# Short variance and logit products placed one by one between the embedding products of an audio tower

### What is the reference?

```python
def _layernorm(x, axis=-1, eps=1e-05):
    m = jnp.mean(x, axis=axis, keepdims=True)
    v = jnp.var(x, axis=axis, keepdims=True)
    return (x - m) / jnp.sqrt(v + eps)

# tokens: x (64, 375, 128), padded; patches of P = 16 frames every S = 8
tokens = jnp.einsum('bnpd,edp->bne', patches, Wr) + b
# attention: 8 heads of 16, softmax over the 46 tokens of a clip
# router of the expert layer, 64 experts, K = 42 kept
logits = x @ router_w + router_b
probs = jax.nn.softmax(logits, axis=-1)
top_w, top_idx = jax.lax.top_k(probs, K)
top_w = jax.nn.softmax(top_w, axis=-1)
comb = jnp.zeros((N, E), x.dtype).at[jnp.arange(N)[:, None], top_idx].set(top_w)
h = jax.nn.gelu(jnp.einsum('td,edh->teh', xt, w1) + b1, approximate=False)
y = jnp.einsum('teh,ehd->ted', h, w2) + b2
out = jnp.einsum('ted,te->td', y, comb)

h = tok(x)
h = h + attn(_layernorm(h))
h = h + ffn(_layernorm(h))
```

### What does the change do?

The embedding routine takes a function `between` that is called after each of its three products with a slot number, 0 to 5 over the two taps of a position. In slots 0 to 3 it issues the variance products that are due at that position, one in each; in slots 0 to 2 the logit products, one in each. The group issues ahead of the position's transposes are taken out. The waits for the squares (variance) and for the normalized rows (logits) move with the first product of each, the signals with the last. The groups that are worked on after the mixed turns keep the old form.

```diff
--- before.py
+++ after.py
@@ -577,7 +577,7 @@
                                       ident[0:rows, 0:rows])
                 mm.then_inc(s_xt, 1)
 
-            def embed(g, f):
+            def embed(g, f, between):
 
                 r, s = f % STRIDE, f // STRIDE
                 hi = xT_hi[:, g % 2, r, CLIPS * s:CLIPS * s + GN]
@@ -589,16 +589,28 @@
                 if s == 0:
                     pe.wait_ge(s_xt_lo, g * XT_STEPS + r + 1)
                 o = ps[:, TOKEN_BANK, 0:GN]
-                pe.matmul(o, w_h, lo, start=(f == 0), stop=False)
-                pe.matmul(o, w_l, hi, start=False, stop=False)
-                mm = pe.matmul(o, w_h, hi, start=False, stop=(f == PATCH - 1))
+                pe.matmul(o, w_h, lo, start=(f == 0), stop=False, skip_group_check=True)
+                between(3 * s)
+                pe.matmul(o, w_l, hi, start=False, stop=False, skip_group_check=True)
+                between(3 * s + 1)
+                mm = pe.matmul(o, w_h, hi, start=False, stop=(f == PATCH - 1), skip_group_check=True)
                 if f == PATCH - 1:
                     mm.then_inc(s_tok, 1)
+                between(3 * s + 2)
 
             def centre(g, l, bank):
 
                 pe.matmul(ps[:, bank, 0:GN], centring[:, :], hT[:, g * GN:(g + 1) * GN],
                           start=True, stop=True).then_inc(l["xc"], 1)
+
+            def variance_of(n, l, bank, sq, a):
+
+                if a == 0:
+                    pe.wait_ge(l["sq"], n + 1)
+                mm = pe.matmul(ps[0:PN, bank, GN + 2 * a:GN + 2 * a + 1], sq[:, a * PN:(a + 1) * PN], ones_mean[:, 0:1],
+                               start=True, stop=True)
+                if a == GP - 1:
+                    mm.then_inc(l["var"], 1)
 
             def variance(n, l, bank, sq):
 
@@ -629,9 +641,20 @@
 
             def products(t, k):
 
+                def between(slot):
+
+                    for n in due(t, k, "variance"):
+                        if slot < GP:
+                            variance_of(n, l2, norm_bank(n), norm_buffers(n)[0], slot)
+                    if k == 1 and first_norm(t) is not None and slot < GP:
+                        variance_of(first_norm(t), ln, LN_BANK, sq, slot)
+                    for n in due(t, k, "logits"):
+                        if slot < RT:
+                            logits_of(n, slot)
+
                 g, r0 = embedded(t)
                 for f in (r0 + k, r0 + k + STRIDE):
-                    embed(g, f)
+                    embed(g, f, between)
 
             def unit(t, k):
 
@@ -765,6 +788,15 @@
 
                 spread(g, l2, norm_bank(g), norm_buffers(g)[1])
 
+            def logits_of(g, k):
+
+                if k == 0:
+                    pe.wait_ge(l2["xn"], g + 1)
+                out = ps[:, norm_bank(g), k * E:(k + 1) * E]
+                mm = pe.matmul(out, norm_buffers(g)[2][:, rt_cols[k]:rt_cols[k] + P], rw_sb[:, :], start=True, stop=True)
+                if k == RT - 1:
+                    mm.then_inc(r_s["lg"], 1)
+
             def logits(g):
 
                 pe.wait_ge(l2["xn"], g + 1)
@@ -797,12 +829,8 @@
                         values_in(t - 3)
                     if pos == 0 and first_norm(t) is not None:
                         first_centre(first_norm(t))
-                    for g in due(t, pos, "variance"):
-                        second_variance(g)
                     if pos == 1 and quad(t, 4) is not None:
                         flip(t - 4)
-                    if pos == 1 and first_norm(t) is not None:
-                        variance(first_norm(t), ln, LN_BANK, sq)
                     if pos == 2 and quad(t, 4) is not None:
                         weigh(t - 4)
                     if pos == 2 and quad(t, 3) is not None:
@@ -813,8 +841,6 @@
                         project_out(t - 4)
                     if pos == 3 and first_norm(t) is not None:
                         spread_halves(first_norm(t), ln, LN_BANK)
-                    for g in due(t, pos, "logits"):
-                        logits(g)
                     for g in due(t, pos, "combine"):
                         combine(g, t - 2)
                     for g in due(t, pos, "centre"):
```

### What did one profiled run look like?

One profiled execution on the slowest core, in us unless ns is written; L12 is line 12 of the kernel. 1 busy time (PEld: TensorE's weight loads), 2 busy tenths in 40 slices (PEclk: granted clock), 3 DMA queues, 4 the chain that ended last, 5 costly groups with the idle time before them and its releaser, 6 DMA issues.

```text
span 1243.8 us, 21849 instructions
## 1 busy us (share of the span) xinstructions
PE 1232.4 (99%) x6894; PEld 1045.9 (84%) x6894; DVE 1088.9 (88%) x1417; ACT 951.6 (77%) x1455; POOL 209.6 (17%) x266
## 2 busy tenths in 40 slices
PE   9999999999999999999999999999999999999998
PEld 8888888788888888888888888888888888888887
DVE  3467778999999999999999999999999999999997
ACT  3465566888888888888888888888888888888886
POOL 2345656111111100001111111111111111111110
PEclk9999999999999999999999999999999999999999
DMA  6222201433332333333333323333333333333331
GB/s 188 76 76 68 59 10 36 145 115 114 114 114 114 114 114 114 114 113 109 109 108 108 107 108 107 111 108 108 114 114 114 114 114 114 114 114 114 114 106 49
DMA packets 45665, 129.74 MB, mean 104 GB/s; under 512 B 4800, under 2 KB 30016, under 8 KB 37568
## 3 DMA queue, kind: packets, MB, share of 16 engines
q1 hardware_dynamic: 45632, 129.29, 31.6%
HBM read 127.01 MB, written 2.26 MB: 104 GB/s over the span
## 4 chain that ended last, share of the span: by engine, by line
PE 91%; DVE 3%; issue 2%; POOL 2%; ACT 1%; ACTq 0%; POOLq 0%
PE ps L875 14%; PE ps L873 14%; PE ps L874 13%; PE ps L853 13%; PE ps L854 13%; PE ps L852 13%; PE ps L548 1%; PE ps L576 1%; PE ps L710 1%; PE ps L592 1%; PE ps L594 1%; PE ps L593 1%; PE ps L698 1%; PE ps L607 1%; PE ps L600 1%
## 5 line engine op out<-in xcount | busy, mean ns | idle before, releaser
L1178 ACT ACTIVATE gbuf<-ps,b_col 128x512 f32<-128x512 f32 (+1 forms) x768 | 510.1, 665 | 187.2 <-PE ps L854 185.7
L1465 DVE TENSOR_TENSOR gbuf<-gbuf,cbuf 128x1024 f32<-128x1024 f32 (+1 forms) x384 | 453.8, 1183 | 74.2 <-ACT gbuf L1178 59.3
L1471 DVE TENSOR_TENSOR parts_lo<-gbuf,parts_hi 128x1024 fp32r<-128x1024 f32 (+1 forms) x384 | 475.6, 1239 | 0.6 <-ACT parts_hi L1202 0.4
L1186 ACT ACTIVATE parts_hi<-gbuf 128x896 fp32r<-128x896 f32 x376 | 381.9, 1016 | 0.2 <-DVE gbuf L1465 0.2
L873 PE MATMUL ps<-parts_lo,w_hi 128*128 128x512 f32 (+1 forms) x768 | 293.3, 382 | 0.7 <-DVE parts_lo L1471 0.7
L853 PE MATMUL ps<-x_hi,w_lo 128*128 128x512 f32 (+1 forms) x768 | 294.0, 383 | 0.0
L854 PE MATMUL ps<-x_hi,w_hi 128*128 128x512 f32 (+1 forms) x768 | 293.9, 383 | 0.0
L875 PE MATMUL ps<-parts_hi,w_hi 128*128 128x512 f32 (+1 forms) x768 | 293.9, 383 | 0.0
L852 PE MATMUL ps<-x_lo,w_hi 128*128 128x512 f32 (+1 forms) x768 | 293.1, 382 | 0.0
L874 PE MATMUL ps<-parts_hi,w_lo 128*128 128x512 f32 (+1 forms) x768 | 292.8, 381 | 0.0
L873 PEld LDWEIGHTS ps<-parts_lo,w_hi 128*128 128x128 f32 x768 | 144.3, 188 | 28.1 <-DVE parts_lo L1471 1.5
(11 more groups left out here) (149 smaller groups left out, 865.0 us busy)
## 6 DMA issues: line engine op xcount, KB each, us to landing
cbuf<-comb_scratch SPq DMA_DIRECT2D x62, 1472.0 KB, 6.4
w_raw<-in_L_ffn_w SPq DMA_DIRECT2D x128, 128.0 KB, 5.9
gbuf<-in_x SPq DMA_DIRECT2D x28, 256.0 KB
gbuf<-in_x SPq DMA_DIRECT2D x14, 224.0 KB
cbuf<-comb_scratch SPq DMA_DIRECT2D x4, 512.0 KB, 4.7
out_y<-cbuf SPq DMA_DIRECT2D x5, 256.0 KB, 2.2
W_raw<-in_L_tok_W SPq DMA_DIRECT2D x1, 1024.0 KB, 5.0
xn<-in_x SPq DMA_DIRECT2D x4, 256.0 KB
```

Source lines behind the costliest of these rows:

```text
L1178: act.activation(gbuf[:, gs, s:s + m], ps[:, up_bank(n, t), 0:m], ACT.Gelu, bias=b1_col[:, b, :]).then_inc(gelu_done, 1)
L1186: act.activation(g_hi[:, gs, s:s + n], gbuf[:, gs, s:s + n], ACT.Copy).then_inc(hi_done, 1)
L1465: dve.tensor_tensor(gbuf[:, gs, s:s + n], gbuf[:, gs, s:s + n], cbuf[:, cs, s:s + n], ALU.mult).then_inc(mul_done, 1)
L1471: dve.tensor_tensor(g_lo[:, gs, s:s + n], gbuf[:, gs, s:s + n], g_hi[:, gs, s:s + n].bitcast(F32), ALU.subtract).then_inc(lo_done, 1)
```

### How fast was the old version?

| quantity | value |
|---|---|
| median of 3 runs | 1245.98 us (1245.7 to 1246.68) |
| profiled execution, its own time | 1245.63 us |
| its span | 1243.8 us |
| granted TensorE clock | 1.0 of full speed |
| TensorE busy | 1232.4 us (99%), 6894 products |
| TensorE weight loads busy | 1045.9 us (84%) |
| VectorE busy | 1088.9 us (88%) |
| ScalarE busy | 951.6 us (77%) |
| GpSimd busy | 209.6 us (17%) |

### What was predicted before the run?

In the mixed turns TensorE's issue time plus a few waits for the normalization chain was taken as the bound; 1246 + 1.3 + 2.5 - 0.7 gave about 1249 us, predicted as 1249.0 us, range 1245.0 to 1253.0.

### Did it help?

The edit hardly moved the run time (+0.39%).

| quantity | before | after |
|---|---|---|
| median | 1245.84 us (6 runs) | 1250.49 us (6 runs, 1249.85 to 1252.81) |
| ratio, with its 95% interval | | 1.0039 [1.0029, 1.0049] |
| span of the profiled execution | 1243.8 us | 1248.8 us |
| TensorE busy | 1232.4 us | 1236.0 us |

The account below looks back on a forecast made before the run.

Parts of the forecast that it names:

- Bare weight loads: TensorE, mixed turns: each variance product between embedding products takes 0.175 us in place of 0.148 us, +1.3 us for 48.
- Late variance: Chain from variance to spreading product: variance ready about 1.1 us later, two or three of twelve groups paying fully, +2.5 us.
- Waits that embedding work would cover: TensorE, mixed turns: embedding work now covers waits for the squares and the normalized rows, -0.7 us.
- Logits at about zero: Logit products between embedding products: two 128-column weight loads bare before and after, so about zero cost.

### Why was the prediction right, and where its steps were not?

**The outcome.** The kernel is 4.65 us slower (ratio 1.0039, interval 1.0029 to 1.0049) mainly because the moved products deliver their results later and others wait for them. By the positions of the traces, the late variance adds 1.45 us at three spreads and the late logits 1.43 us at position 0 of four turns; weight loads that nothing covers add 1.58 us where the variance products stand (with these alone interleaved) and about 0.3 us where the logits stand. The forecast was 1249.0 us, slower, as the sum of 1.3 us for weight loads and 2.5 us for late variances, less 0.7 us for covered waits. The direction held and two of its mechanisms are there, but that the sum came so close is in part luck: the late variance was put about 1 us too high, the covered waits weren't there, and the late logits, about 2 us, were left out.

**The two halves.** With the variance products alone interleaved the kernel took 2.3 us more than before (ratio 1.0018), with the logit products alone also 2.3 us more (ratio 1.0021). Together that is the loss. By the positions the halves are 2.53 and 2.36 us, 0.41 us more than the 4.48 us of both together. The forecast put all of it on the variances.

**Bare weight loads: right.** The forecast said that a one-column product between long ones hides one of its two weight loads and lays bare that of the long product behind it: 0.175 us for a variance product in place of 0.148 us, 1.3 us over 48 of them. The trace shows 0.19 us (embedding products 0.36 us apart around a variance product, 0.17 us apart without), and the twelve positions grew by 1.58 us in the run with the variances alone. That is 0.13 us each and not four times 0.04 us, since the three transposes no longer stand behind the variance products and take 0.25 us in place of 0.29 us. (The Trainium skill, "TensorE: Matmul & The Clock Gate", section "LDWEIGHTS (loading the stationary operand)", gives a load as its columns divided by 1.2, in ns: an estimate by it is 77 ns for 92 columns and 107 ns for 128, 184 ns together; the trace's 74 ns per variance load in a row and 0.19 us for the pair agree.) With the four variance products as one block behind the fourth embedding product, a position grew by 0.05 us in place of 0.13 us; so about 0.08 us of each group is the taking apart itself.

**Late variance: right in kind, too large.** The forecast let two or three of twelve groups pay about 1.1 us each, 2.5 us. The lateness has that size: counted from the start of the position, VectorE adds eps at 2.03, 3.33 and 3.04 us in turns 2, 4 and 6, where it was at 0.94, 2.25 and 1.94 us. But only turn 2 paid nearly all of it, 0.95 us at the spread; turns 4 and 6 paid 0.25 us each, the chain having slack there for the rest. All three were the same to 0.01 us when the variances stood about as late but in one block. The forecast saw no slack since it took TensorE to wait at all twelve spreads; but the row that it read (5.1 us, 12 times) counts ten weight loads and two products, and at the spreads of turns 4 and 6 TensorE did not wait. In turns 8 to 14 the spreads moved by -0.14 to +0.05 us, since VectorE came to the sum late anyway or the wait for GpSimd's diagonals took back what the position ahead had lost. The term was 1.45 us, and about 0.5 us came back elsewhere.

**Waits that embedding work would cover: wrong.** The forecast took off 0.7 us for waits for the squares and for the normalized rows. TensorE had no such wait in the mixed turns to lose: its products waited 0.3 us for the squares in all and wait 0.3 us after, and their weight loads 0.9 us before and after, at groups that stand behind the mixed turns and weren't moved. A wait for the normalized rows shows at none of the moved logit products either.

**Logits at about zero: the step that failed.** The forecast held that a logit product has two 128-column loads bare before and after the change, and so costs nothing. That nearly held for their own positions, which grew by 0.05 to 0.07 us each when only the logits were interleaved, 0.29 us of the 2.36 us of that run. It left out what the variances had been given, the cost of being late. VectorE starts the routing of the logits 0.35 us later (0.37 in place of 0.72 us ahead of the next turn's queries product). In its queue stands the residual, which the values products wait for; behind the routing in ScalarE's queue stand the exponentials and the tokens, which the centring product waits for. Position 0 of four turns grew by 0.36 us each though it holds none of the moved products: 1.43 us. In turns 8 and 10 the chain had no slack to begin with: TensorE waited 0.16 us for the tokens there before; in turns 12 and 14 it showed no such wait. With the residual moved ahead of the routing the position stayed at 4.14 us, for the tokens held it; with the tokens alone moved ahead of the exponentials it took about 3.9 us, for the residual held it, and position 1 took the difference back; with both moved it fell to 3.39 us in two of the turns and 3.73 us in the other two, below the 3.78 us of before. That shows the two queues as the carriers to position 0. (The same page of the Trainium skill, section "Architectural detail: the array is 16× 32×32, not 1× 128×128", calls the queues of ScalarE and VectorE strictly first in, first out; the traces agree, with the residual and the tokens behind operations that wait for the logits and both 0.36 us later.) With the logits alone interleaved, 0.28 us more lie at position 1 of turns 12 and 14, and that part goes through VectorE's queue as well: TensorE's loads there wait for GpSimd, which waits for VectorE, and with the residual moved ahead the wait is gone and the position is back at the 2.98 us that it takes with the variances alone.

**What stays open.** Freed in both queues, position 0 gave 0.75 us in turns 8 and 10, but position 1 took back 0.44 us, waiting for GpSimd; what then limits turn by turn wasn't followed further. The two moves of order weren't tried on the kernel before, so what they would gain there, apart from undoing the lateness, isn't known. With the logits alone interleaved, the spreads of turns 12 and 14 take 0.19 us more, and with both interleaved they don't; why was not tried.

### What carries over to other kernels?

A one-column product takes its time in the weight load, so putting it between long products does not hide it: one of its loads hides, but the long product behind it loses the cover of its own (0.19 us against 0.148 us in a row). Before a small product with a result that others wait for is moved back, follow the result through every engine that reads it, and look at what stands behind the reader in that engine's queue: here 0.29 us at the moved logits themselves became 2.36 us, most of it through the queues of VectorE and ScalarE. When undoing such a wait, look for a second path of like length, and for the next wait in the position behind.

### What was not expected of the hardware?

Outside the first position, where input arrives, the mixed turns repeat between executions almost to the trace's resolution: positions that a change doesn't touch differ by 0.01 to 0.03 us between the kernels. Only one execution, that of the kernel with the residual and the tokens both moved, lost 1.6 us in turns 2 and 3, where nothing had been changed against the kernel after, which is why its sum over all the mixed turns isn't given. Its trace shows why: TensorE's granted clock was at 0.50, the lower of its two levels (1.2 in place of 2.4 GHz), from 35.0 to 38.3 us, and embedding products followed each other at 0.31 us in place of 0.17 us. The row gives the stretch, then busy time of TensorE, its weight loads and the other engines; 0.50 is the granted clock:

```profile
35.00:38.30 3.30, 3.30 (x13) 3.22 (x12) 1.09 (x2) 0.65 (x2) 0.00 (x0) 0.50 0.08 20
```

Just before that, TensorE had stood idle 1.73 us ahead of the spread of turn 2. In the trace of the kernel after, the same idle time (1.72 us) was followed by the full clock, so that it brings the fall isn't shown. Otherwise, effects of 0.05 us in one place could so be read off single traces, far below what the run times tell apart (1.0009 to 1.0027 is the interval of one ratio).
